# A mixture of experts computed only for each token's two chosen experts, through regions in DRAM

### Which function is being tuned?

```python
def _L0_ffn_ref(x, router_w, w1, w2):             # x: (64, 64, 128); E = 8, w1: (8, 128, 256), w2: (8, 256, 128)
    tokens = x.reshape(-1, hidden)
    logits = tokens @ router_w.T
    topk_vals, topk_idx = jax.lax.top_k(logits, 2)
    weights = jax.nn.softmax(topk_vals, axis=-1)
    h = jax.nn.gelu(jnp.einsum('td,edf->etf', tokens, w1), approximate=False)
    out_all = jnp.einsum('etf,efd->etd', h, w2)   # every expert for every token
    gathered = jnp.take_along_axis(jnp.transpose(out_all, (1, 0, 2)), topk_idx[:, :, None], axis=1)
    return jnp.sum(weights[:, :, None] * gathered, axis=1).reshape(x.shape)

x = x + _L0_xcond_ref(_layernorm(x), ...)         # attention, cross attention, gated feed-forward
x = x + _L0_ffn_ref(_layernorm(x), router_w, w1, w2)
```

### What does the change do?

The last phase keeps the feed-forward layer, the layer norm and the router. The expert work in it is taken out. Instead, ranks of each token within its experts are computed by two small matmuls, and GpSimd scatters each token's normalised row, with its place and its share, to the next free rows of two experts' regions in DRAM: four indirect DMAs of 128 rows for each group. A new phase then takes 72 tiles of 128 rows (8192 rows, padded for each expert), reads the tile's region and weight column through registers, runs one expert on it, and scatters the 128 output rows by an indirect DMA to a second DRAM array. At the end the two contributions of every token are read back, added to the residual, and stored. Before that, the regions (33,792 rows of 130 words) are filled with blanks from the SyncE queue during attention. The loops over groups in the attention phase (in part) and the last phase are unrolled.

```diff
@@ def attention_phase
             ff.load_x(sp, 1, 1)
+            moe.fill(sp)
...
-            with sp.Fori(0, NG - 3, 2) as i:
-                later(i + 2, 0)
-                later(i + 3, 1)
+            for k in range(2, NG):
+                later(k, k % 2)
...
@@ def attention_phase, steps (the same in feed_forward_phase)
                 body(a, 0, 0)
-                with eng.Fori(0, NG - 5, 2) as i:
-                    body(a, i + 1, 1)
-                    body(a, i + 2, 0)
-                for g in range(NG - 3, NG):
+                for g in range(1, NG):
                     body(a, g, g % 2)
...
@@ def feed_forward_phase, GpSimd
+            def send(k, u):
+                pool.wait_ge(s_slot, k + 1)
+                pool.wait_ge(s_share, k * 3 + 3)
+                nc.gpsimd.tensor_copy(row[u][:, :, 1, 0:D], row[u][:, :, 0, 0:D])
+                nc.gpsimd.tensor_copy(row[u][:, :, :, D:D + 1].bitcast(U32), place_of[:, bass.ds(k * 2, 2), :].unsqueeze(3))
+                nc.gpsimd.tensor_copy(row[u][:, :, :, D + 1:D + 2], share[u][:].unsqueeze(3)).then_inc(s_row, 1)
+                pool.wait_ge(s_row, k + 1)
+                for t in range(2):
+                    for c in range(2):
+                        pool.indirect_dma_start(moe.rows, bass.IndirectOffsetOnAxis(slot[u][:, t, c:c + 1], axis=0),
+                                                row[u][:, t, c, :], None).then_inc(s_sent[u], 16)
...
                     nc.gpsimd.tensor_tensor(xrstd[:], xvar[:], mem["neg_half"][:, 0:2], ALU.pow).then_inc(s_xr, 1)
+                if not (static and g < 0):
+                    send(g, u)
+                if not (static and g >= NG - 1):
                     pool.wait_ge(s_place, g + 2)
                     nc.gpsimd.tensor_tensor(ratio[:], euler[:], diff[:], ALU.pow).then_inc(s_ratio, 1)
...
@@ def feed_forward_phase, VectorE
                 if ahead and now:
                     ff.gated(dve, g + 1, 0)
+                if now:
+                    slots(g, u)
                 if stats_ahead:
                     intake.statistics(dve, g + 2)
                 if ahead and now:
                     for c in range(1, FB):
                         ff.gated(dve, g + 1, c)
-                if now:
-                    mixture(g, u)
...
-                    add_experts(g, u, 0)
...
@@ def feed_forward_phase, TensorE
+            def rank(k):
+                pe.wait_ge(s_many, k * 2 + 2)
+                nc.tensor.matmul(rps[:, 0:2 * E], below[:], many[:, 0:2, :], start=True, stop=False, skip_group_check=True)
+                nc.tensor.matmul(rps[:, E:3 * E], ones[:], many[:, 0:3:2, :], start=False, stop=True,
+                                 skip_group_check=True).then_inc(s_rank, 1)
...
-                for e in range(E - 1):
-                    if ahead and now and 2 <= e < 2 + FB:
-                        ff.hidden(pe, g + 1, 1 - u, e - 2)
-                    if now:
-                        expert_hidden(g, u, e)
                 if ahead and now:
+                    ff.hidden(pe, g + 1, 1 - u, 0)
+                if now:
+                    rank(g)
+                if ahead and now:
+                    for c in range(1, FB):
+                        ff.hidden(pe, g + 1, 1 - u, c)
                     ff.output(pe, g + 1)
...
+def expert_phase(nc, sizes, mem, ff, moe, out):
+    NX, NY = 8, 4
...
+        def _(sp):
+            sp.wait_ge(s_table, 1)
+            for i in range(TILES):
+                if i % LOADED == 0:
+                    _, rows_of = nc.values_load_multi_w_load_instructions(
+                        table[0:1, 1, i:i + LOADED], [mybir.EngineType.SP], min_val=0, max_val=moe.n_rows - P)
+                if i >= NX:
+                    sp.wait_ge(s_back[(i - NX) % NY], returned(i - NX))
+                sp.dma_start(xt[i % NX][:], moe.rows[bass.ds(rows_of[i % LOADED], P), :]).then_inc(s_xt[i % NX], 16)
+            for i in range(TILES - NY, TILES):
+                sp.wait_ge(s_back[i % NY], returned(i))
+            for j in range(JOINTS):
...
+                joint_load(sp, 0, j)
...
+                joint_load(sp, 1, j)
...
+        def _(pool):
+            for i in range(TILES):
+                pool.wait_ge(s_y, i + 1)
+                pool.indirect_dma_start(moe.back, bass.IndirectOffsetOnAxis(xt[i % NX][:, D:D + 1].bitcast(U32), axis=0),
+                                        yt[i % NY][:], None).then_inc(s_back[i % NY], 16)
...
+        def _(act):
+            for s in range(TILES + 3):
...
+                    nc.scalar.copy(x_hi[s % 2][:], xps[s % 2][:, 0:P]).then_inc(s_xhi, 1)
...
+                    nc.scalar.activation(h[i % 2][:], hps[i % 2][:, 0:F], ACT.Gelu).then_inc(s_h, 1)
...
+                    if i >= NY:
+                        act.wait_ge(s_back[i % NY], returned(i - NY))
+                    nc.scalar.activation(yt[i % NY][:], ops[i % 2][:, 0:D], ACT.Copy,
+                                         scale=xt[i % NX][:, D + 1:D + 2]).then_inc(s_y, 1)
...
+        def _(pe):
...
+                    nc.tensor.transpose(xps[s % 2][:, 0:P], xt[s % NX][:, 0:D], ident[:]).then_inc(s_xps, 1)
...
+                    for c in range(EB):
+                        ins = nc.tensor.transpose(tps[i % 2][:, P * c:P * c + P], h[i % 2][:, P * c:P * c + P], ident[:])
...
+                    o, cols = hps[i % 2][:, 0:F], bass.ds(columns[i], F)
+                    nc.tensor.matmul(o, x_hi[i % 2][:], e1_hi[:, cols], start=True, stop=False)
+                    nc.tensor.matmul(o, x_hi[i % 2][:], e1_lo[:, cols], start=False, stop=False)
+                    nc.tensor.matmul(o, x_lo[i % 2][:], e1_hi[:, cols], start=False, stop=True).then_inc(s_hps, 1)
...
+                    for c in range(EB):
+                        ins = nc.tensor.matmul(ops[i % 2][:, 0:D], hT[i % 2][:, c, :], e2_columns[:, bass.ds(columns[i] + c * D, D)],
+                                               start=c == 0, stop=c == EB - 1)
```

More of the change, by code:

```diff
@@ L8 @@
 U32 = mybir.dt.uint32
+I32 = mybir.dt.int32
 ALU = mybir.AluOpType
@@ L16 @@
 EPS = 1e-5
+CAP = 4096
+ROW = 130
 def landed(k, u):
@@ L905, in feed_forward_phase @@
         denom = sb("denom", [P, 2])
[L906 to L909, removed]
-        xps = ps("xps", [P, BANK])
[L912 to L916, removed]
+        share = [sb(f"share{u}", [P, 2, 2]) for u in range(2)]
+        chosen = sb("chosen", [P, 2, 2, E])
+        many = sb("many", [P, 3, E])
+        ahead_of = sb("ahead_of", [P, 2, E])
+        spread = sb("spread", [P, 2, 2, E])
+        slotf = sb("slotf", [P, 2, 2])
+        slot = [sb(f"slot{u}", [P, 2, 2], U32) for u in range(2)]
+        xps = ps("xps", [P, BANK])
+        rps = ps("rps", [P, BANK])
         s_const = sem("const")
@@ L933, in feed_forward_phase @@
         s_ratio = sem("ratio")
[L934 to L940, removed]
+        s_chosen = sem("chosen")
+        s_many = sem("many")
+        s_rank = sem("rank")
+        s_slot = sem("slot")
+        s_share = sem("share")
+        s_row = sem("row")
+        s_sent = [sem(f"sent{u}") for u in range(2)]
         block = ctx.enter_context(nc.Block())
-        def job_start(job):
-            return job * OB + max(job - (2 * HALVES - 2), 0)
         def steps(eng, body):
@@ L950, in steps, with sent @@
             body(0, 0)
[L951 to L954, removed]
+            for g in range(1, NG):
                 body(g, g % 2)
+        def sent(k, u):
+            return (k - u) * 32 + 64
         @block.sync
@@ L959, in body @@
             def body(g, u):
-                if isinstance(g, int) and g < 0:
+                if isinstance(g, int) and (g < 0 or g >= NG - 2):
                     return
[L963 to L967, removed]
+                sp.wait_ge(s_xy, g + 1)
@@ L968, in _ @@
+                ff.load_x(sp, g + 2, u)
             steps(sp, body)
-            for u in range(2):
-                sp.wait_ge(s_out[u], landed(NG - 2 + u, u))
         @block.gpsimd
         def _(pool):
-            nc.gpsimd.iota(iota[:], [[1, E]], base=0, channel_multiplier=0,
-                           allow_small_or_imprecise_dtypes=True).then_inc(s_const, 1)
             nc.gpsimd.memset(euler[:], 2.718281828459045).then_inc(s_const, 1)
-            pool.wait_ge(s_const, 2)
+            pool.wait_ge(s_const, 1)
@@ L987, in _ @@
             steps(pool, body)
+            for u in range(2):
+                pool.wait_ge(s_sent[u], sent(NG - 2 + u, u))
         @block.scalar
         def _(act):
-            def expert(g, e):
-                act.wait_ge(s_eh, g * E + (e + 1))
-                nc.scalar.activation(eh[e][:], hps[e % 2][:], ACT.Gelu).then_inc(s_eg, 1)
             def body(g, u):
@@ L1083, in add_experts @@
[L1083 to L1099, removed]
-                        ins = nc.vector.tensor_scalar(ot, src, w, None, ALU.mult)
-                    else:
-                        to = ot if e % 2 else xt
```

(249 more changed lines are left out.)

148 lines of the change are left out of this document (58 added, 90 removed).

### Where does the old version spend its time?

How to read it: one execution, slowest core, us unless ns; L and a number is a source line. 1 busy time by engine, 2 the same in 40 slices (tenths; PEclk the granted TensorE clock), 3 DMA queues, 4 the chain that set the end, 5 groups by cost and what they waited for, 6 DMA issues and landing times. The chain is left out here.

```text
span 1058.1 us, 23019 instructions
## 1 busy us (share of the span) xinstructions
PE 1027.9 (97%) x8223; PEld 860.2 (81%) x8223; DVE 686.0 (65%) x1909; ACT 705.0 (67%) x1214; POOL 259.1 (24%) x317
## 2 busy tenths in 40 slices
PE   6789999999999999999999999999799999999998
PEld 5767778777877777777877778777699999999998
DVE  4845665556655665556655666556478788787875
ACT  3378888788878888787878788788443434334342
POOL 3522323222322324222322323234111111111110
PEclk7799999999999999999999999999899999999999
DMA  7030000000000000000000000000000000000000
GB/s 255 21 109 1 1 0 0 0 0 0 0 0 1 1 6 6 7 5 10 5 5 5 5 10 5 6 2 1 1 11 11 20 10 15 15 10 20 11 20 11
DMA packets 22921, 16.45 MB, mean 16 GB/s; under 512 B 1323, under 2 KB 21377, under 8 KB 22881
## 3 DMA queue, kind: packets, MB, share of 16 engines
q1 hardware_dynamic: 18240, 13.37, 4.1%
q10 hardware_dynamic: 4240, 2.13, 0.7%
q0 software_dynamic: 400, 0.41, 0.1%
HBM read 13.81 MB, written 2.10 MB: 15 GB/s over the span
## 5 line engine op out<-in xcount | busy, mean ns | idle before, releaser
L422 ACT COPY attn_V<-attn_ring 64x512 f32<-64x512 f32 x512 | 297.5, 581 | 109.9 <-PE attn_ring L538 102.2
L370 POOL TENSOR_TENSOR attn_P<-attn_P,attn_inv 128x1024 f32<-128x1024 f32 x64 | 122.0, 1906 | 391.4 <-DVE attn_inv L441 391.4
L432 DVE TENSOR_REDUCE attn_top<-two_banks 128x16 f32<-128x1024 f32 x64 | 78.4, 1224 | 170.5 <-PE two_banks L519 170.5
L505 PE MATMUL attn_ring<-s_hi,A_hi 128*128 128x256 f32 x512 | 149.2, 291 | 7.3 <-PEq L612 4.6
L393 ACT COPY attn_G<-attn_ring 128x512 f32<-128x512 f32 x256 | 138.1, 599 | 19.1 <-PE attn_ring L507 6.9
L993 ACT ACTIVATE ff_eh<-ff_hps 128x512 f32<-128x512 f32 x128 | 76.6, 598 | 111.2 <-PE ff_hps L1170 106.8
L507 PE MATMUL attn_ring<-s_hi,A_lo 128*128 128x256 f32 x512 | 146.1, 285 | 0.0
L506 PE MATMUL attn_ring<-s_lo,A_hi 128*128 128x256 f32 x512 | 144.9, 283 | 0.0
L560 PEld LDWEIGHTS attn_ops<-attn_V,attn_PT 128*64 128x64 f32 x2048 | 110.5, 137 | 24.2 <-issue 22.6
L560 PE MATMUL attn_ops<-attn_V,attn_PT 128*64 128x128 f32 x2048 | 125.9, 276 | 1.3 <-ACT attn_PT L393 1.3
L519 PE MATMUL two_banks<-attn_G,hT 128*64 128x512 f32 x512 | 124.0, 605 | 0.7 <-ACT attn_G L393 0.7
(11 more groups left out here) (131 smaller groups left out, 1943.9 us busy)
## 6 DMA issues: line engine op xcount, KB each, us to landing
set_x<-in_x ACTq DMA_DIRECT2D x4, 512.0 KB, 14.7
c_in<-in_ctx SPq DMA_DIRECT2D x16, 128.0 KB, 2.1
x<-in_x SPq DMA_DIRECT2D x16, 128.0 KB, 2.1
out<-x SPq DMA_DIRECT2D x16, 128.0 KB, 1.8
set_w<-in_L_xcond_attn_wq SPq DMA_DIRECT2D x2, 512.0 KB, 7.6
set_w<-in_L_xcond_attn_wk SPq DMA_DIRECT2D x2, 512.0 KB, 7.9
set_w<-in_L_xcond_attn_wv SPq DMA_DIRECT2D x2, 512.0 KB, 8.8
set_wo<-in_L_xcond_attn_wo SPq DMA_DIRECT2D x2, 512.0 KB, 11.7
```

Source lines behind the costliest of these rows:

```text
L370: nc.gpsimd.tensor_tensor(pr[:], pr[:], inv[p][:].unsqueeze(2).to_broadcast([P, H, S]), ALU.mult).then_inc(s_P, 1)
L422: ins = nc.scalar.copy(V[u][rows, 2 * p + b, QC * c:QC * c + QC, :], ring[(values[p] + i) % RING][rows, :])
L432: nc.vector.tensor_reduce(top[:], sc, AX_X, ALU.max).then_inc(s_top, 1)
L505: nc.tensor.matmul(out, A_hi[:, h, :], s_hi_buf[u][:], start=True, stop=False)
```

### How fast was the old version?

| | |
|---|---|
| time, median of 3 runs | 1062.19 us (1060.28 to 1064.2) |
| the profiled execution, span | 1058.1 us |
| TensorE (PE) busy | 1027.9 us, 97% |
| ScalarE (ACT) busy | 705.0 us, 67% |
| VectorE (DVE) busy | 686.0 us, 65% |
| GpSimd (POOL) busy | 259.1 us, 24% |
| 0 to 45 us (setup) | PE busy 32.84 us, granted clock 0.73 |
| 800 to 900 us (last phase) | PE busy 100.00 us, DVE 81.76, ACT 40.64, POOL 11.84; granted clock 1.00 |

### Did it help?

Run time went up by 12.6%.

The changed kernel took 1196.74 us (median of 4 runs, 1191.82 to 1199.81) against 1062.07 us: 1.126 times the time, 95% interval 1.124 to 1.128. That is slower by 134.7 us, inside the range that was forecast.

A forecast was written before the change was run, and what follows sets the result against it. TensorE bounds the last phase before; afterwards a chain bounds its groups and a matmul-to-scatter loop the added tiles. 1062 - 30 + 25 + 151 + 30 = 1238, shaded to 1220 us, range 1115 to 1325.

The forecast's parts named there:

- its 5 us of work: Last phase: with 112 matmuls, about 13 us, taken out of a group, TensorE needs only about 5 us for what stays.
- about 16.5 us a group in place of 18.4: Last phase: a group's remaining chain takes about 16.5 us, 2 us less than before, 30 us in all.
- The four parts that made up the 16.5 us: Last phase: feed-forward and output 7 us; residual, statistics, power 3; normalising, transposing, copying, logits 2.5; top two, rank, slots 4.
- The scatters of rows to the experts' regions run mostly beside the chain: Last phase: GpSimd's four scatters a group run mostly beside the roughly 16.5 us of other steps.
- About 25 us from the last group to the first tile: Start of the new phase: draining the last scatter, the table and the first loads cost about 25 us.
- 2.1 us a tile, 151 us: New phase: a loop through matmul, Gelu, transpose, next matmul, ScalarE and a scatter bounds each tile; 72 tiles take 151 us.
- the 1.5 us a tile: New phase: four output buffers allow 1.5 us a tile if a GpSimd transfer lands 5.1 us after issue.
- TensorE's own work 1 us: New phase: a tile needs about 10 matmuls, 1 us of TensorE.
- 30 us for reading back and the last store: End of the new phase: reading back eight pairs of pieces, 2.1 us or more a load, and the last store add 30 us.
- The fill costs nothing: Attention phase: filling the regions runs under attention and should cost nothing.
- The sum was 1238 us: Whole kernel: 1062 - 30 + 25 + 151 + 30 = 1238 us.
- Shading the sum to 1220 us: Whole kernel: the sum of 1238 us was lowered to a forecast of 1220 us.

### Why was the prediction right, and which of its steps missed?

The main cause of the 134.7 us: the change took the experts' work out of a place where most of it was hidden, and put it in one where all of it counts. With everything of the experts removed (the fill of the regions kept) the kernel took 972.6 us. So the experts cost 1062.2 - 972.6 = 89.6 us in the kernel before, and cost 1196.7 - 972.6 = 224.1 us in the changed one, though it computes a quarter of the expert rows, apart from padding. In the profiled executions the spans with and without experts lie 1190.1 - 971.0 = 219.1 us apart: 31.7 us of it in the last phase's fifteen steps between groups, 187.1 us behind them.

Point by point:

- *TensorE would not finish a group in its 5 us of work, since a chain of dependent steps over four engines stays; about 16.5 us a group in place of 18.4.* The mechanism is right. The profile after shows 15.8 us, 39.7 us less over fifteen steps where 30 were forecast. That was the fastest of the four executions; with sixteen tile buffers in the new phase, which leave the groups as they are, the profiled execution had 16.7 us. The chain without ranks, slots and scatters takes 13.7 us; with 52 idle matmuls a group, which bring the granted clock to 1.00, the full chain still takes 14.9 us. So latency holds the group, not TensorE's work and only a little its clock. The four parts that made up the 16.5 us were not measured one by one.
- *The scatters of rows to the experts' regions run mostly beside the chain.* Ranks, slots and scatters together lengthen a group by 2.1 us in the profiled executions; GpSimd still waits 5 to 6 us a group for VectorE's variance. Right.
- *About 25 us from the last group to the first tile.* Measured 1029.3 - 999.1 = 30.2 us.
- *2.1 us a tile, 151 us, bounded by the loop with a scatter that lands after 5.1 us, perhaps at the lower clock.* The size came near, the bound is wrong. From the first tile's transpose (1029.3 us) to the start of the last scatter (1162.8 us) it took 133.5 us, 1.80 us between tiles. A scatter landed after 2.3 us; the 5.1 us came from a small transfer of the setup. Even 5.1 us over four output buffers is 1.3 us and not the 1.5 us a tile that was taken from it, and the way from 1.5 to 2.1 us rests on no row, so part of the nearness is luck. Nor was TensorE's own work 1 us: at 1.29 us a tile it was busy 97% of the time. What filled the tile up from 1.29 us was TensorE's loading of eight weight addresses into registers, 3.0 us in every eight tiles, and behind it the ring of eight tile buffers, in which a tile's load waits for the scatter of the tile eight before. With constants in place of the registers of SyncE and TensorE the kernel took 1170.4 us, 26 us less; with constants and sixteen buffers 1160.6 us and 1.29 us a tile; with sixteen buffers alone 1196.1 us, no change that could be measured, though the tiles passed in 119.4 in place of 127.5 us and the pauses for the registers stayed. The lower clock had a share: 0.59 in the 7 us behind one of these pauses.
- *30 us for reading back and the last store.* Measured 1190.1 - 1162.8 = 27.3 us.
- *The fill costs nothing.* The first group of the last phase came 2.4 us later than before, and 2.1 us later in the kernel without experts, which also fills. Right to within these 2 us; loops were unrolled in both kernels too, so how much of them the fill has stays open.
- *A term was left out.* The kernel before also had a tail behind its last transposes, 1058.1 - 1036.4 = 21.7 us of the last group's experts, which the change removes and the sum didn't credit. The sum was 1238 us: 39.7 for 30 returned, 21.7 not credited, 133.5 for 151 and 27.3 for 30, against 30.2 for 25 and 2.4 for nothing, make 44.0 us less in the spans. Shading the sum to 1220 us rested on no row, and that it went the right way was luck.

The Trainium skill, page "DMA: Bandwidth & Descriptors", section "Anatomy of one DMA", gives a GpSimd-issued transfer about 2.0 us plus its bytes over 436 GB/s. For a scatter of 64 KB (128 rows of 512 bytes) that is an estimate of 2.15 us, and the trace agrees with 2.3 us; by it the scatter would have been no candidate for the bound. For the setup's transfer of 0.5 KB the same rule gives an estimate of 2.0 us, and the trace has 5.1 us; there the measurement decides. The Trainium skill, the same page, section "Latency and other measured facts", puts the floor of a `tensor_load` at about 600 ns. The trace has a median of 717 ns on TensorE, above that floor, and 532 ns on SyncE, below it, where the measurement decides; the eight register operations of 146 ns behind each load take longer still.

### What carries over to other kernels?

Before work is taken off the busiest engine, ask what the rest of the stage takes by itself: here the busy engine was hiding a chain of 13.7 us a group, so removing even all of the expert work returned 90 us of 1062. Work moved into a phase of its own pays for all of itself, with its ends; here these were 30 us ahead and 27 us behind. In a loop whose addresses come from registers, look at the sequencer of the engine that uses them: the load stands in its order like any other instruction. Sixteen tile buffers in place of eight brought the tiles' data over 10 us early and still left TensorE's pause of 3 us in every eight tiles. Before a wait is put down to the work that a chain of waits names, check that the named transfer is the one that was needed.

### What did the runs show of the hardware that was not expected?

- An indirect scatter of 128 rows kept GpSimd for 0.96 us and landed 2.3 us after its issue, with rows of 512 bytes; far cheaper than the 5.1 us of a small setup transfer of the same engine. Why that one took longer stays open.
- Loading eight values into registers held TensorE for about 3.0 us: 0.72 us for the load and 0.15 us of register operation, with gaps, for each value.
- With TensorE partly idle its granted clock moved between means of 0.58 and 0.73 from one stretch to another of the same execution, and a group's length between 17.4 and 15.5 us with it. With 16 idle matmuls a group it was 0.79 in 800 to 900 us, with 52 it was 1.00.
- Behind a pause for register loads the granted clock was 0.59 for 7 us, in which TensorE had no gap, and two tiles took 2.16 and 2.13 us in place of about 1.29.
